# Attention and gated feed-forward on 8 cores: the tiles of p made by GpSimd and, for the late half, by ScalarE, and scores of single query tiles

## The chip, the cores and the metric

The kernel runs on all 8 cores of one Trainium2 chip. Each core takes one of the 8 sequences of the batch and runs the same program; nothing passes between the cores. The metric is the device time in microseconds of the slowest core.

## The reference

The input x is (8, 2048, 1024) in float32; the weights are int32 and are scaled by 1/127.

```python
xn = layernorm(x)                       # over the last axis, eps 1e-5
logp = log_softmax(xn); p = exp(logp)
neg_ent = sum(p * logp, -1)
cross = einsum('bid,bjd->bij', p, logp)
kl = neg_ent[:, :, None] - cross
attn = softmax(-kl, -1)
att = einsum('bij,bjd->bid', attn, xn)
h = silu(xn @ wg.T) * (xn @ wu.T)       # 3072 hidden
out = x + att + h @ wd.T
```

## The kernel before

A core's 2048 tokens are 16 tiles of 128 (`NT`). The softmax over keys needs only `p_i . xn_j - lse_j`, because what belongs to query i alone falls out; so a score is a product of p and xn, and its evacuation is `exp(score - lse_j)`.

**Stage 1, the tiles and the early scores.** For tile k: VectorE takes mean and variance (`stats`, lines 560 to 567), ScalarE makes rstd by Ln and Exp (`rstd`, 483 and 486), VectorE makes -mean*rstd (`neg_mean_rstd`, 572, a scalar_tensor_tensor of two 128x1 tensors). From these GpSimd makes xn in bfloat16 (line 290, 128x1024 from float32), which SP turns by a DMA transposition into `xnT` (271). ScalarE makes e = exp(xn) in float32 in one of two buffers `scr`, with its sum (`exp_tile`, 494); VectorE the reciprocal of the sum and p = e * reciprocal in bfloat16 in one of two buffers `ptile` (`p_tok`, 579 and 586); ScalarE Ln of the reciprocal (`neg_lse`, 501). p of tiles 0 to 7 (`EARLY`) is transposed by TensorE (`transp_p`, 329) and copied from PSUM by VectorE (`evac_pT`, 593); p of tiles 8 to 15 by a DMA transposition that SP issues (265) ahead of that of xn of the next tile. SP loads x five tiles ahead (256).

Each engine has this in one order by hand. In VectorE's loop at step k stand `p_tok(k-1)`, `neg_mean_rstd(k)`, `stats(k+1)` and, up to k = 8, `evac_pT(k-1)`. In ScalarE's: `rstd(k)`, half of the evacuations of the score units of step k-1, `exp_tile(k)`, `neg_lse(k-1)`, the other half. In TensorE's: half of the score units of step k, `transp_p(k-1)`, the other half, and for k = 1, 2, 3 eight matmuls whose result is not used (`warm`, 320; 24 of them stand at the start). `p_tok(t)` for t from 10 on waits until the DMA transposition of tile t-2 has landed, since it writes the same buffer.

A score unit (j, t0, n) is the scores of key tile j with n query tiles from t0: 8 matmuls of n*128 columns (line 344, `score`). `score_units()` lays them out over the steps: for the query groups 0 to 3 and 4 to 7, keys up to k-2 (later k-3, and from step 12 on, by `LATE`, k-4), as pairs of query tiles, or four at once where both pairs are due, with at most `QUARTERS` = 10 query tiles a step. Units are numbered from 0 in that order; there are 41 of them, 18 with two query tiles and 23 with four, 128 quarters together. They take the PSUM banks 0, 1, 6, 7 in turn, so that unit n waits for the evacuation of unit n-4 (`evac_score`, line 512).

**Stage 2, attention.** For each of 16 query tiles, 16 keys times three matmuls (lines 366, 368, 370), and VectorE adds the result to x (600 to 611). The scores of groups 8 to 11 and 12 to 15 (16 units of four each, banks 0 and 1) stand behind the attention of the first and the second four query tiles.

**Stage 3, feed-forward.** Six blocks of 512 hidden rows: gate and up (lines 393, 407), Silu on ScalarE (545), the product on VectorE (643), down (443) and the addition to x (649). GpSimd issues the loads of the weights. The result goes out tile by tile (278).

Of the kernel before, what the change touches and what calls it, by code (L numbers as in the profile page):

```python
# [15 lines left out]
D = 1024  # L16
# [17 lines left out]


WARM = {-1: 24, 1: 8, 2: 8, 3: 8}

LATE = 11

# [3 lines left out]
def score_units():  # L43

    done, at = set(), {}
    for k in range(NT + 2):
        at[k], quarters = [], 0  # L50
        room = QUARTERS if k <= NT else 8 * NT


        keys = NT if k > NT else max(k - 1 - (k > 6) - (k > LATE), 0)
        for t0 in (0, 4):
            for j in range(keys):
                halves = [(j, t, 2) for t in (t0, t0 + 2)
                          if (j, t) not in done and t + 1 <= k - 2]
                if len(halves) == 2:
                    halves = [(j, t0, 4)]  # L60
                for u in halves:
                    if quarters + u[2] <= room:
                        at[k].append(u)
                        quarters += u[2]
                        done.update((j, t) for t in range(u[1], u[1] + u[2], 2))
    return at
# [28 lines left out]
def build_nc():  # L95
# [15 lines left out]
    with contextlib.ExitStack() as ctx:  # L111
# [24 lines left out]
        st_s = sb("st_s", [128, NT], F32)  # L136
        st_rs = sb("st_rs", [128, NT], F32)
        st_nls = sb("st_nls", [128, NT], F32)
        recd = sb("recd", [128, 2], F32)
# [18 lines left out]
        s_rs = sem("recip_sum")  # L158
        s_pc = sem("p_tok")
        s_pTe = sem("pT_ev")  # L160
        s_rec = sem("att_rec")
        s_ate = sem("att_ev")
        s_hact = sem("hact")
        s_acc = sem("out_acc")

        s_xnc = sem("xn_tok")

        s_lnv = sem("lnvar")
        s_rstd = sem("rstd")
        s_exp = sem("exp")  # L170
        s_nls = sem("neg_lse")
        s_m1e = sem("score_ev")
        s_silu = sem("silu")
# [9 lines left out]
        def xs(t):  # L183
            return x_sb[:, t * D:(t + 1) * D]
# [59 lines left out]
        def _(sy):  # L244
# [15 lines left out]
            for t in range(3, 5):  # L260
                load_x(t)
            for k in range(NT + 1):
                if k > EARLY:
                    sy.wait_ge(s_pc, k)
                    sy.dma_start(
                        out=dc_view(pT_gu[:, :], k - 1),
                        in_=p_sl(k - 1, 0, D),
                        transpose=True).then_inc(s_pTd[k - 1], 16)
                if k < NT:
                    sy.wait_ge(s_xnc, k + 1)  # L270
                    sy.dma_start(  # L271
                        out=dc_view(xnT[:, :], k), in_=xtok_sl(k, 0, D),
                        transpose=True).then_inc(s_xnTd[k], 16)
                if k + 5 < NT:
                    load_x(k + 5)
            for tt in range(NT - 1):
                sy.wait_ge(s_acc, (NBLK - 1) * NT + tt + 1)
                sy.dma_start(out=o_r[:, tt, :], in_=xs(tt)).then_inc(s_out, 16)
# [8 lines left out]
        def _(g):  # L287
            for t in range(NT):
                g.wait_ge(s_nmr, t + 1)
                g.tensor_scalar(  # L290
                    out=xtok_sl(t, 0, D), in0=xs(t),
                    scalar1=st_rstd[:, t:t + 1], scalar2=st_nmr[:, t:t + 1],
                    op0=ALU.mult, op1=ALU.add).then_inc(s_xnc, 1)
            for b in range(NBLK):
                o = (b % 2) * 8192
# [184 lines left out]
        def _(a):  # L480
# [8 lines left out]
            def exp_tile(t):  # L489
                a.wait_ge(s_nmr, t + 1)  # L490
                if t >= 2:

                    a.wait_ge(s_pc, t - 1)
                a.activation(e32_sl(t), xs(t), AF.Exp,  # L494
                             bias=st_nmr[:, t:t + 1],
                             scale=st_rstd[:, t:t + 1],
                             accum_out=st_s[:, t:t + 1]).then_inc(s_exp, 1)

            def neg_lse(t):
# [24 lines left out]
            for k in range(NT + 3):  # L524
# [10 lines left out]
                for _u in range(late // 2):  # L535
                    evac_score(n)
                    n += 1
            while n < len(UNITS):
                evac_score(n)
                n += 1  # L540
# [13 lines left out]
        def _(v):  # L554
# [21 lines left out]

            def p_tok(t):
                v.wait_ge(s_exp, t + 1)
                v.reciprocal(st_rs[:, t:t + 1],
                             st_s[:, t:t + 1]).then_inc(s_rs, 1)  # L580
                v.wait_ge(s_rs, t + 1)
                if 2 <= t < EARLY + 2:
                    v.wait_ge(s_pTr, t - 1)
                elif t >= EARLY + 2:
                    v.wait_ge(s_pTd[t - 2], 16)
                v.tensor_scalar(
                    out=p_sl(t, 0, D), in0=e32_sl(t),
                    scalar1=st_rs[:, t:t + 1], scalar2=None,
                    op0=ALU.mult).then_inc(s_pc, 1)

# [31 lines left out]
            for k in range(NT + 1):  # L622
                if k >= 1:
                    p_tok(k - 1)
                if k < NT:
# [3 lines left out]
                if 1 <= k <= EARLY:  # L629
                    evac_pT(k - 1)  # L630
            for ii in range(NT):
                attend_evac(ii)
# [57 lines left out]
```

## Time and profile before

| what | us |
|---|---|
| median of 3 runs | 754.05 |
| the three runs | 749.76, 844.16, 754.05 |
| the profiled execution | 752.38 |
| its span on the slowest core (core 0) | 750.7 |
| spans of the other cores | 747.0 to 748.8 |
| TensorE busy, core 0 | 736.4 (98%) |
| VectorE, ScalarE, GpSimd busy, core 0 | 244.2, 124.6, 29.0 |

The span runs from the first to the last instruction of a core; the time of the execution is 1.7 us longer. PE is TensorE, PEld its weight loads, DVE is VectorE, ACT ScalarE, POOL GpSimd, and SPq and ACTq are DMA issues. A row of the timeline has the start, the duration, engine, line, operation and operands, and in brackets how long the engine sat idle before it and what ended that. Matmuls are pipelined: the duration of a run of them reaches over the start of the next one.

### The profile page before, as it was taken

What the parts mean: (1) busy time and instruction counts of PE and PEld (TensorE: products, weight loads), DVE (VectorE), ACT (ScalarE), POOL (GpSimd) and SP (SyncE); (2) the same over time, 40 slices, a digit from 0 to 9 for tenths busy, and PEclk for the clock granted to TensorE, in tenths of its full rate; (3) what the DMA queues carried; (4) which work ended last, traced back from release to release, by engine and by line L of the source; (5) the groups of instructions that cost most, each with busy time, mean ns of one, the idle gap of its engine ahead of it and who ended that gap; (6) DMA issues with size and microseconds to landing.
All of it is one profiled execution on the core that took longest, in us unless ns stands there. A gap on an engine that the chain in (4) does not pass through costs nothing.

```text
span 750.7 us, 9303 instructions; the slowest of 8 cores (747.0 to 750.7 us)
## 1 busy us (share of the span) xinstructions
PE 736.4 (98%) x3713; PEld 366.2 (49%) x3772; DVE 244.2 (33%) x301; ACT 124.6 (17%) x204; POOL 29.0 (4%) x38
## 2 busy tenths in 40 slices
PE   7998999999999999999999999999999999999997
PEld 3653564664666544444444444444444444444443
DVE  6853020020022111551137211641147111731156
ACT  5866104103100111001110111001110111001100
POOL 2321000000000100000000000000000000000000
PEclk9999999999999999999999999999999999999999
DMA  9997000000510580621024300630042300000037
GB/s 237 248 171 133 1 1 1 1 1 0 92 23 1 89 136 1 103 37 29 1 37 76 58 1 0 113 57 1 0 65 48 56 1 1 0 1 1 1 153 295
DMA packets 33306, 42.58 MB, mean 57 GB/s; under 512 B 26352, under 2 KB 26608, under 8 KB 30960
## 3 DMA queue, kind: packets, MB, share of 16 engines
q0 software_dynamic: 2592, 18.88, 15.2%
q1 hardware_dynamic: 30240, 22.45, 12.5%
q8 instruction: 31, 0.51, 0.3%
q10 hardware_dynamic: 432, 0.66, 0.2%
q14 instruction: 11, 0.09, 0.1%
HBM read 46.17 MB, written 8.39 MB: 73 GB/s over the span
## 4 chain that ended last, share of the span: by engine, by line
PE 93%; DMA 3%; issue 1%; SPq 1%; DVE 1%; POOL 0%; ACT 0%; DVEq 0%; ACTq 0%; POOLq 0%
PE ps L393 22%; PE ps L407 22%; PE ps L443 22%; PE ps L344 12%; PE ps L370 5%; PE ps L366 5%; PE ps L368 5%; DMA pT_gu<-ptile 1%; SPq L271 1%; DMA x_sb<-x 1%; DMA xnT<-xntok 1%; POOL xntok L290 0%; PE ps L329 0%; PE ps L433 0%; DVE st_bn L564 0%
## 5 line engine op out<-in xcount | busy, mean ns | idle before, releaser
L393 PE MATMUL ps<-xnT,pT_gu 128*128 128x512 bf16 x753 | 172.3, 379 | 0.8
L407 PE MATMUL ps<-xnT,pT_gu 128*128 128x512 bf16 x752 | 172.3, 379 | 0.8
L443 PE MATMUL ps<-ex_hd 128*128 128x512 bf16 x745 | 164.2, 379 | 0.8
L643 DVE TENSOR_TENSOR ex_hd<-scr,ps 128x1024 bf16<-128x1024 f32 x48 | 58.6, 1222 | 279.8 <-ACT scr L545 279.8
L649 DVE SCALAR_TENSOR_TENSOR x_sb<-ps,x_sb 128x1024 f32<-128x1024 f32 x95 | 115.8, 1224 | 41.3 <-PE ps L443 41.3
L407 PEld LDWEIGHTS ps<-xnT,pT_gu 128*128 128x128 bf16 x768 | 75.2, 98 | 90.6
L393 PEld LDWEIGHTS ps<-xnT,pT_gu 128*128 128x128 bf16 x768 | 75.1, 98 | 90.5
L443 PEld LDWEIGHTS ps<-ex_hd 128*128 128x128 bf16 x760 | 74.4, 98 | 89.7
L545 ACT ACTIVATE scr<-ps 128x1024 f32<-128x1024 f32 x48 | 49.1, 1023 | 413.5 <-PE ps L407 413.4
L344 PE MATMUL ps<-pT_gu,xnT 128*128 128x512 bf16 (+1 forms) x572 | 113.1, 356 | 3.2 <-ACT ex_hd L512 2.1
L344 PEld LDWEIGHTS ps<-pT_gu,xnT 128*128 128x128 bf16 x584 | 56.9, 98 | 57.5 <-issue 6.1
L370 PE MATMUL ps<-xntok,ex_hd 128*128 128x341 bf16 x256 | 78.9, 308 | 0.0
L366 PE MATMUL ps<-xntok,ex_hd 128*128 128x342 bf16 x256 | 78.9, 308 | 0.0
L368 PE MATMUL ps<-xntok,ex_hd 128*128 128x342 bf16 x256 | 78.9, 308 | 0.0
L512 ACT ACTIVATE ex_hd<-ps,st_nls 128x512 bf16<-128x512 f32 (+1 forms) x73 | 45.0, 631 | 99.0 <-PE ps L344 99.0
L600 DVE RECIPROCAL recd<-ps 128x1 f32<-128x1 f32 x16 | 2.7, 168 | 157.3 <-PE ps L370 157.3
L368 PEld LDWEIGHTS ps<-xntok,ex_hd 128*128 128x128 bf16 x256 | 24.9, 97 | 12.9
L366 PEld LDWEIGHTS ps<-xntok,ex_hd 128*128 128x128 bf16 x256 | 24.9, 97 | 12.9
L370 PEld LDWEIGHTS ps<-xntok,ex_hd 128*128 128x128 bf16 x256 | 24.9, 97 | 12.7
L494 ACT ACTIVATE scr<-x_sb,st_nmr,st_rstd 128x1024 f32<-128x1024 f32 x16 | 19.8, 1239 | 13.0 <-DVE st_nmr L572 13.0
L290 POOL TENSOR_SCALAR xntok<-x_sb,st_rstd,st_nmr 128x1024 bf16<-128x1024 f32 x16 | 19.1, 1194 | 45.4 <-DVE st_nmr L572 45.4
L302 POOL DMA_DIRECT2D pT_gu<-wg x6 | 3.3, 558 | 345.4 <-PE ps L407 217.3
(32 smaller groups left out, 126.7 us busy)
## 6 DMA issues: line engine op xcount, KB each, us to landing
o<-x_sb SPq DMA_DIRECT2D x15, 512.0 KB, 2.8
x_sb<-x SPq DMA_DIRECT2D x14, 512.0 KB, 5.6
pT_gu<-wg POOLq DMA_DIRECT2D x6, 1024.0 KB, 10.4
pT_gu<-wu POOLq DMA_DIRECT2D x6, 1024.0 KB, 16.0
ex_hd<-wd POOLq DMA_DIRECT2D x6, 1024.0 KB, 9.7
x_sb<-x SPq DMA_DIRECT2D x2, 256.0 KB, 4.7
x_sb<-x ACTq DMA_DIRECT2D x2, 256.0 KB, 5.0
xnT<-xntok SPq DMA_TRANSPOSE x16, 5.1
```

The costliest lines, as they stand in the source:

```text
L344: ins = te.matmul(bank(SCORE_BANK[n], nt * 128), xnT_sl(dc, j * 128, 128), pT_sl(dc, t0 * 128, nt * 128), start=(dc == 0), stop=(dc == NDC ...
L366: te.matmul(bank(bk, C3), lhsT, xtok_sl(j, 0, C3), start=st_, stop=sp_)
L368: te.matmul(bank(bk + 1, C3), lhsT, xtok_sl(j, C3, C3), start=st_, stop=sp_)
L370: ins = te.matmul(bank(bk + 2, C3 - 1), lhsT, xtok_sl(j, 2 * C3, C3 - 1), start=st_, stop=sp_)
L393: te.matmul(gate[:, q * 512:(q + 1) * 512], wg_sl(b, dc, hcb), xnT_sl(dc, th * 1024 + q * 512, 512), start=(dc == 0), stop=(dc == NDC - 1))
L407: ins = te.matmul(up[:, q * 512:(q + 1) * 512], wu_sl(b, dc, hcb), xnT_sl(dc, th * 1024 + q * 512, 512), start=(dc == 0), stop=(dc == NDC ...
L443: ins = te.matmul(out[:, q * 512:(q + 1) * 512], hact_sl(hcb, tt * 128, 128), wd_sl(b, hcb, q * 512, 512), start=(hcb == 0), stop=(hcb == ...
L494: a.activation(e32_sl(t), xs(t), AF.Exp, bias=st_nmr[:, t:t + 1], scale=st_rstd[:, t:t + 1], accum_out=st_s[:, t:t + 1]).then_inc(s_exp, 1)
L512: a.activation(ex_sl(sg, j, t0 % 4 * 128, nt * 128), bank(SCORE_BANK[n], nt * 128), AF.Exp, bias=st_nls[:, j:j + 1]).then_inc(s_m1e, 1)
L545: a.activation(e32_sl(idx), unit2((2 * idx) % 4), AF.Silu, scale=S127).then_inc(s_silu, 1)
L643: v.tensor_tensor(out=hact_sl(hcb, th * 1024, 1024), in0=e32_sl(idx), in1=unit2((2 * idx + 1) % 4), op=ALU.mult).then_inc(s_hact, 1)
L649: v.scalar_tensor_tensor(out=xs(tt), in0=unit2(tt % 4), scalar=S127SQ, in1=xs(tt), op0=ALU.mult, op1=ALU.add).then_inc(s_acc, 1)
```

## The change

VectorE's `p_tok` goes. `recip_sum(t)` keeps the reciprocal. For tiles 0 to 7 GpSimd makes p by the same product (with a second operation, an addition of 0) right before xn of the next tile. For tiles 8 to 15 ScalarE makes p afresh from x, as exp(x*rstd + (-mean*rstd) + ln(1/sum)), once the steps of all tiles are through and before the evacuations of the scores of group 8 to 11; the bias `st_pb` is one addition on VectorE, behind the last `neg_lse`. The DMA transpositions of p move on SP behind those of xn. `exp_tile` waits for p only up to tile 9, `p_late` from tile 10 on for the transposition of tile t-2.

In `score_units()` `LATE` goes: keys stay at k-3 to the end. Query tiles 2, 3, 4 and 5 are used singly as they come in (tiles 0, 1 and 6, 7 in pairs as before). There are 49 early units then: 16 with one query tile, 10 with two, 23 with four. Steps 3 to 8 hold 4, 5, 7, 9, 5, 6 query tiles where they held 4, 2, 10, 4, 10, 6; those from 9 on hold as many as before. In units: step 3 units 0 and 1, step 4 units 2 to 5, step 5 units 6 to 9, step 6 units 10 to 15, step 7 units 16 to 20.

```diff
--- before.py
+++ after.py
@@ -33,9 +33,8 @@
 EARLY = 8
 
 
+
 WARM = {-1: 24, 1: 8, 2: 8, 3: 8}
-
-LATE = 11
 
 QUARTERS = 10
 
@@ -50,19 +49,24 @@
         at[k], quarters = [], 0
         room = QUARTERS if k <= NT else 8 * NT
 
-
-        keys = NT if k > NT else max(k - 1 - (k > 6) - (k > LATE), 0)
+        keys = NT if k > NT else max(k - 1 - (k > 6), 0)
         for t0 in (0, 4):
             for j in range(keys):
                 halves = [(j, t, 2) for t in (t0, t0 + 2)
-                          if (j, t) not in done and t + 1 <= k - 2]
+                          if not {(j, t), (j, t + 1)} & done
+                          and t + 1 <= k - 2]
                 if len(halves) == 2:
                     halves = [(j, t0, 4)]
+
+                halves += [(j, t, 1) for t in (t0 + 2 - t0 // 2, t0 + 3 - t0 // 2)
+                           if (j, t) not in done and t <= k - 2
+                           and (j, t // 2 * 2, 2) not in halves
+                           and (j, t0, 4) not in halves]
                 for u in halves:
                     if quarters + u[2] <= room:
                         at[k].append(u)
                         quarters += u[2]
-                        done.update((j, t) for t in range(u[1], u[1] + u[2], 2))
+                        done.update((j, t) for t in range(u[1], u[1] + u[2]))
     return at
 
 
@@ -135,6 +139,7 @@
         st_nmr = sb("st_nmr", [128, NT], F32)
         st_s = sb("st_s", [128, NT], F32)
         st_rs = sb("st_rs", [128, NT], F32)
+        st_pb = sb("st_pb", [128, NT], F32)
         st_nls = sb("st_nls", [128, NT], F32)
         recd = sb("recd", [128, 2], F32)
         ps = ctx.enter_context(nc.psum_tensor("ps", [128, 4096], F32))
@@ -156,19 +161,21 @@
         s_mv = sem("meanvar")
         s_nmr = sem("neg_mean_rstd")
         s_rs = sem("recip_sum")
-        s_pc = sem("p_tok")
         s_pTe = sem("pT_ev")
+        s_pb = sem("p_bias")
         s_rec = sem("att_rec")
         s_ate = sem("att_ev")
         s_hact = sem("hact")
         s_acc = sem("out_acc")
 
         s_xnc = sem("xn_tok")
+        s_pc = sem("p_tok")
 
         s_lnv = sem("lnvar")
         s_rstd = sem("rstd")
         s_exp = sem("exp")
         s_nls = sem("neg_lse")
+        s_pl = sem("p_late")
         s_m1e = sem("score_ev")
         s_silu = sem("silu")
 
@@ -259,20 +266,18 @@
             sy.dma_start(out=sb_id[:, :], in_=id_hbm[:, :]).then_inc(s_id, 16)
             for t in range(3, 5):
                 load_x(t)
-            for k in range(NT + 1):
-                if k > EARLY:
-                    sy.wait_ge(s_pc, k)
-                    sy.dma_start(
-                        out=dc_view(pT_gu[:, :], k - 1),
-                        in_=p_sl(k - 1, 0, D),
-                        transpose=True).then_inc(s_pTd[k - 1], 16)
-                if k < NT:
-                    sy.wait_ge(s_xnc, k + 1)
-                    sy.dma_start(
-                        out=dc_view(xnT[:, :], k), in_=xtok_sl(k, 0, D),
-                        transpose=True).then_inc(s_xnTd[k], 16)
+            for k in range(NT):
+                sy.wait_ge(s_xnc, k + 1)
+                sy.dma_start(
+                    out=dc_view(xnT[:, :], k), in_=xtok_sl(k, 0, D),
+                    transpose=True).then_inc(s_xnTd[k], 16)
                 if k + 5 < NT:
                     load_x(k + 5)
+            for t in range(EARLY, NT):
+                sy.wait_ge(s_pl, t - EARLY + 1)
+                sy.dma_start(
+                    out=dc_view(pT_gu[:, :], t), in_=p_sl(t, 0, D),
+                    transpose=True).then_inc(s_pTd[t], 16)
             for tt in range(NT - 1):
                 sy.wait_ge(s_acc, (NBLK - 1) * NT + tt + 1)
                 sy.dma_start(out=o_r[:, tt, :], in_=xs(tt)).then_inc(s_out, 16)
@@ -285,12 +290,26 @@
 
         @block.gpsimd
         def _(g):
-            for t in range(NT):
+            def xn_tok(t):
                 g.wait_ge(s_nmr, t + 1)
                 g.tensor_scalar(
                     out=xtok_sl(t, 0, D), in0=xs(t),
                     scalar1=st_rstd[:, t:t + 1], scalar2=st_nmr[:, t:t + 1],
                     op0=ALU.mult, op1=ALU.add).then_inc(s_xnc, 1)
+
+            def p_tok(t):
+                g.wait_ge(s_rs, t + 1)
+                if t >= 2:
+                    g.wait_ge(s_pTr, t - 1)
+                g.tensor_scalar(
+                    out=p_sl(t, 0, D), in0=e32_sl(t),
+                    scalar1=st_rs[:, t:t + 1], scalar2=0.0,
+                    op0=ALU.mult, op1=ALU.add).then_inc(s_pc, 1)
+
+            for k in range(NT):
+                if 1 <= k <= EARLY:
+                    p_tok(k - 1)
+                xn_tok(k)
             for b in range(NBLK):
                 o = (b % 2) * 8192
                 rows = slice(b * 128, (b + 1) * 128)
@@ -488,13 +507,23 @@
 
             def exp_tile(t):
                 a.wait_ge(s_nmr, t + 1)
-                if t >= 2:
+                if 2 <= t < EARLY + 2:
 
                     a.wait_ge(s_pc, t - 1)
                 a.activation(e32_sl(t), xs(t), AF.Exp,
                              bias=st_nmr[:, t:t + 1],
                              scale=st_rstd[:, t:t + 1],
                              accum_out=st_s[:, t:t + 1]).then_inc(s_exp, 1)
+
+            def p_late(t):
+
+                if t < EARLY + 2:
+                    a.wait_ge(s_pTr, t - 1)
+                else:
+                    a.wait_ge(s_pTd[t - 2], 16)
+                a.activation(p_sl(t, 0, D), xs(t), AF.Exp,
+                             bias=st_pb[:, t:t + 1],
+                             scale=st_rstd[:, t:t + 1]).then_inc(s_pl, 1)
 
             def neg_lse(t):
                 a.wait_ge(s_rs, t + 1)
@@ -535,6 +564,9 @@
                 for _u in range(late // 2):
                     evac_score(n)
                     n += 1
+            a.wait_ge(s_pb, 1)
+            for t in range(EARLY, NT):
+                p_late(t)
             while n < len(UNITS):
                 evac_score(n)
                 n += 1
@@ -574,19 +606,10 @@
                     scalar=-1.0, in1=st_rstd[:, t:t + 1],
                     op0=ALU.mult, op1=ALU.mult).then_inc(s_nmr, 1)
 
-            def p_tok(t):
+            def recip_sum(t):
                 v.wait_ge(s_exp, t + 1)
                 v.reciprocal(st_rs[:, t:t + 1],
                              st_s[:, t:t + 1]).then_inc(s_rs, 1)
-                v.wait_ge(s_rs, t + 1)
-                if 2 <= t < EARLY + 2:
-                    v.wait_ge(s_pTr, t - 1)
-                elif t >= EARLY + 2:
-                    v.wait_ge(s_pTd[t - 2], 16)
-                v.tensor_scalar(
-                    out=p_sl(t, 0, D), in0=e32_sl(t),
-                    scalar1=st_rs[:, t:t + 1], scalar2=None,
-                    op0=ALU.mult).then_inc(s_pc, 1)
 
             def evac_pT(t):
                 v.wait_ge(s_pTr, t + 1)
@@ -621,13 +644,17 @@
             stats(0)
             for k in range(NT + 1):
                 if k >= 1:
-                    p_tok(k - 1)
+                    recip_sum(k - 1)
                 if k < NT:
                     neg_mean_rstd(k)
                 if k + 1 < NT:
                     stats(k + 1)
                 if 1 <= k <= EARLY:
                     evac_pT(k - 1)
+            v.wait_ge(s_nls, NT)
+            v.tensor_tensor(out=st_pb[:, EARLY:NT], in0=st_nmr[:, EARLY:NT],
+                            in1=st_nls[:, EARLY:NT], op=ALU.add).then_inc(
+                                s_pb, 1)
             for ii in range(NT):
                 attend_evac(ii)
             for b in range(NBLK):
```

## Rows read from the trace of the kernel before

**Rows 1.** The cores: span and mean granted clock.
```profile
core 0: 750.7 us, clock 0.997
...
core 4: 748.4 us, clock 0.997
```

**Rows 2.** Core 0 by stretch: length, busy and count by engine, clock, DMA.
```profile
58.16:65.00 6.84, 4.66 (x14) 1.81 (x16) 4.89 (x12) 6.66 (x15) 3.34 (x3) 0.75 1.01 159
...
80.91:746.00 665.09, 662.35 (x3279) 325.44 (x3330) 199.16 (x192) 73.06 (x82) 9.69 (x18) 1.00 0.20 40
```

**Rows 3.** TensorE's timeline, core 0.
```profile
13.70 0.61 PE L329 MATMUL ps<-sb_id,ptile 128*128 128x128 bf16 x8 [0.81 <-DVE ptile L586]
...
15.87 1.04 PE L344 MATMUL ps<-pT_gu,xnT 128*128 128x256 bf16 x8
...
60.29 20.79 PE L344 MATMUL ps<-pT_gu,xnT 128*128 128x512 bf16 x86 [2.13 <-ACT ex_hd L512]
80.91 0.31 PE L366 MATMUL ps<-xntok,ex_hd 128*128 128x342 bf16 x1
...
109.33 1.02 PE L344 MATMUL ps<-pT_gu,xnT 128*128 128x512 bf16 x4
```

**Rows 4.** TensorE's timeline, core 4.
```profile
12.40 0.61 PE L329 MATMUL ps<-sb_id,ptile 128*128 128x128 bf16 x8 [2.77 <-DVE ptile L586]
...
78.60 0.31 PE L366 MATMUL ps<-xntok,ex_hd 128*128 128x342 bf16 x1
```

**Rows 5.** The chain that ended last, core 0: start, duration, what.
```profile
24.08 0.45 PE ps L329 x8
24.53 0.87 PE ps L344 x8
...
59.57 0.58 ACT ex_hd L512
60.15 0.14 issue
```

**Rows 6.** VectorE's timeline around p of tile 12, core 0.
```profile
57.17 0.75 DVE L586 TENSOR_SCALAR ptile<-scr,st_rs 128x1024 bf16<-128x1024 f32 x1 [4.60 <-DMA pT_gu<-ptile]
57.84 0.15 DVE L572 SCALAR_TENSOR_TENSOR st_nmr<-st_mv,st_rstd 128x1 f32<-128x1 f32 x1
```

**Rows 7.** One period of a tile in the timeline, core 0.
```profile
13.46 0.15 DVE L572 SCALAR_TENSOR_TENSOR st_nmr<-st_mv,st_rstd 128x1 f32<-128x1 f32 x1
13.54 0.69 DVE L560 BATCH_NORM_STATS2 st_bn<-x_sb 128x6 f32<-128x512 f32 x1
...
13.77 1.24 ACT L494 ACTIVATE scr<-x_sb,st_nmr,st_rstd 128x1024 f32<-128x1024 f32 x1 [1.05 <-DVE st_nmr L572]
13.79 1.19 POOL L290 TENSOR_SCALAR xntok<-x_sb,st_rstd,st_nmr 128x1024 bf16<-128x1024 f32 x1 [1.95 <-DVE st_nmr L572]
...
15.04 0.67 DVE L593 COPY pT_gu<-ps 128x1024 bf16<-128x1024 bf16 x1
...
15.63 0.15 DVE L579 RECIPROCAL st_rs<-st_s 128x1 f32<-128x1 f32 x1
...
15.96 0.75 DVE L586 TENSOR_SCALAR ptile<-scr,st_rs 128x1024 bf16<-128x1024 f32 x1 [0.18 <-DVE st_rs L579]
...
16.62 0.15 DVE L572 SCALAR_TENSOR_TENSOR st_nmr<-st_mv,st_rstd 128x1 f32<-128x1 f32 x1
```

**Rows 8.** The DMA transpositions of xn, core 0, to 80 us.
```profile
DMA to landing us min/median/max: 3.3/5.1/7.8
```

**Rows 9.** Timeline of one p transposition; groups by form, to 81 us, core 0.
```profile
31.10 0.61 PE L329 MATMUL ps<-sb_id,ptile 128*128 128x128 bf16 x8
...
31.82 0.69 DVE L593 COPY pT_gu<-ps 128x1024 bf16<-128x1024 bf16 x1 [0.55 <-PE ps L329]
...
L512 ACT ACTIVATE ex_hd<-ps,st_nls 128x512 bf16<-128x512 f32 x22 | 14.9, 683 | 8.3 <-PE ps L344 8.3
...
L512 ACT ACTIVATE ex_hd<-ps,st_nls 128x256 bf16<-128x256 f32 x18 | 7.8, 466 | 0.0
```

## The prediction

> **What bounds the kernel now.** I read the cores first: the profiled execution spans 750.7 us on core 0, and the others lie 2 to 4 us below it [rows 1]. TensorE is busy for 98% of the span, so the second view is the busy time by stage: from 80.91 to 746 us it works 662.35 of 665.09 us at full clock [rows 2]. The change touches nothing there. From the start of attention (line 366) to the end of the span there are 750.7 - 80.91 = 669.8 us on core 0, and 748.4 - 78.60 = 669.8 on core 4 [rows 1, 3, 4]. So span = start of attention + 669.8, and the question is only when attention starts, on the core where it starts last.
>
> Before that start TensorE does 128 quarter units of scores. A unit of two query tiles (8 matmuls of 256 columns) takes 0.87 us and a transposition of a p tile (8 of 128 columns) 0.45 us [rows 5], both about 0.054 us for 128 columns, so a single query tile costs 0.43 us and splitting a unit costs TensorE nothing. The work is 128 x 0.43 = 55.2 us, six transpositions 2.7, and 8 warming matmuls 1.7: 59.6 us from the first score at 15.87 [rows 3]; 75.5 would be its earliest end. Core 0 started attention at 80.91. Its timeline has one large hole, 2.13 us before 60.29, which ended with ScalarE's evacuation [rows 3, 5]. Behind it stands VectorE: `p_tok` of tile 12 sat idle for 4.60 us until the DMA transposition of p had emptied its buffer, and `neg_mean_rstd` of the next tile is queued behind it [rows 6]. Then the clock is at half of full speed for part of the stretch (0.75 over 6.84 us: some 1.7 us lost) [rows 2]. Without both core 0 would have started attention at 80.91 - 2.1 - 1.7 = 77.1. Core 4 has no such hole; it is late for another reason, a late first tile (2.77 us idle before its first transposition) [rows 4]. So the execution shows two kinds of core: an undisturbed one that ends 77.1 to 78.6, and one that pays up to 4 us for the queue of p transpositions.
>
> **The late p (tiles 8 to 15).** VectorE no longer makes them, SP no longer issues their eight transpositions between those of xn, and nothing waits for `ptile` in tiles 10 to 15. The hole of core 0 goes, with what followed it: -3.8 us there, nothing on core 4, which had none. The slowest core then is one like core 4, so of the 3.8 the span would get 80.91 - 78.60 = 2.3 us. What comes back: eight Exp of 128x1024 on ScalarE (1.24 us each [rows 7]) and eight transpositions, once the early scores are evacuated. They come in four pairs (two buffers). A DMA transposition lands 3.3 to 7.8 us after issue, median 5.1 [rows 8]; a pair takes 1.24 + 0.1 + that, so 4.6 to 9.1 us, four pairs 19 to 37. With DMA otherwise idle there I take the short end, some 20 us. Needed are they at the first score of group 8 to 11, 109.33 - 80.91 = 28.4 us after attention starts [rows 3], and ScalarE about 2 us later. Cover: 8 us; cost 0. On SP nothing else waits behind them until the outputs at the end; VectorE's new add waits for the last `neg_lse`, before an attention that takes 7 us to give it work. One key tile less of lag from k = 12 (`LATE` gone) costs nothing as long as xn comes at under 3.5 us a tile, and without p in the queue it does.
>
> **GpSimd's p (tiles 0 to 7).** Now the period of a tile is VectorE's: 16.62 - 13.46 = 3.16 us. In it `neg_mean_rstd` to `reciprocal` is 2.17, to p 0.33, p to the next `neg_mean_rstd` 0.66 [rows 7]. After the change VectorE has `reciprocal` and `neg_mean_rstd` in a row, and GpSimd starts p about 0.33 us after the reciprocal (as it starts xn 0.33 after its releaser) and takes 1.19 for a tensor_scalar of this shape [rows 7]. In nearly every tile the reciprocal is ready before rstd, so `neg_mean_rstd` is issued while GpSimd works on p. The trace never shows that pair side by side: xn always follows it. Its price lies between nothing (0.15 us as now; period then ScalarE's, about 2.7) and the whole of p (it ends after GpSimd does). I take the second: `neg_mean_rstd` reads two tensors of SBUF where all that runs beside GpSimd's xn today (`bn_stats`, 0.69 us [rows 7]) reads one. The period is then 2.17 + 0.33 + 1.19 + 0.05 = 3.74, 0.6 longer than now.
>
> The Trainium skill (SBUF — State Buffer, section "Who interferes with whom") states that a VectorE instruction with two SBUF inputs contends with a GpSimd instruction that reads SBUF, and that the one issued second blocks until the first is done. By that the period is the 3.74; no row here shows it, since the two never meet.
>
> Core 0 in steps, with `neg_mean_rstd` of tile k at 10.95 + 3.74(k - 1) instead of 10.32 + 3.15(k - 1): 10.95, 14.7, 18.4, 22.2, 25.9, 29.6. The transposition of p of tile k - 1 can begin 0.1 after it. Tile 1: 14.8 instead of 13.70; with 0.45 and 8 warming matmuls the first score is at 17.0 (+1.1).
>
> **The single units.** The order of TensorE's queue from there: score 0.87, transposition of tile 2 at 18.5 (0.65 waited), score, warming, two singles, transposition 3, one unit of two to 23.7. Scores use four banks in turn, so unit n waits for ScalarE's evacuation n - 4, and ScalarE has half of these behind the Exp of the next tile. An evacuation takes 0.47 us for 256 columns and 0.68 for 512 [rows 9]; 128 columns are not shown, and lie between 0.19 and 0.47 (I take 0.36, the same slope). Unit 5 waits for the evacuation behind Exp of tile 4 (22.2 + 0.25 + 1.24 + 0.1 + 0.5 = 24.35: 0.65 waited), unit 6 for the next (0.6), unit 8 for that behind Exp of tile 5 (25.9 + 2.15 = 28.05: 1.35 waited). At k = 7 five singles follow six units of k = 6: unit 17 waits for evacuation 13, which is behind Exp of tile 7, `neg_mean_rstd` 7, `reciprocal` 6 and `evac_pT` 5. From the transposition of tile 5 that is 0.72 to `evac_pT` [rows 9], 0.59 to the reciprocal [rows 7], 0.1, 0.25, 1.24, 0.1, 0.36 and 0.14 to TensorE [rows 5] = 3.5, beside TensorE's own 0.45 + 4 x 0.43 = 2.2: 1.3 waited. Against these go some 0.5 us that core 0 now waits near 21 us. Transposition 5 starts at 32.8, unit 17 at 36.3, and 102 quarters and two transpositions remain: 44.0 + 0.9. Attention starts at 81.2, against 77.1 undisturbed: **+4.1**.
>
> **The sum.** On the slowest core, 78.6 - 77.1 = 1.5 us behind core 0 by its start: 81.2 + 1.5 = 82.7, span 752.5. The profiled execution took 752.38 us for a span of 750.7, so 1.7 us lie around it: **754.2 us**, 1.8 over the same execution before, and beside the median of the three runs shown (754.05) level. Its fastest run, 749.76, is about 2.6 below the profiled one: an execution without the hole.
>
> **Rivals.** (a) GpSimd does not hold `neg_mean_rstd` up: it comes when rstd is ready, tile 1 again at 10.32. p of tile 1 is 0.5 later all the same (0.44 longer on GpSimd, and behind nothing), first score 16.4; only unit 17's wait (1.3) and two of 0.25 stay. 16.4 + 59.6 + 1.8 = 77.8, slowest core 79.3 to 79.5: span 749.2, time 751.0. For it: `neg_mean_rstd` has one element for each partition; against it, its two inputs. (b) As (a), and evacuations of 128 columns so short, or Exp 7 so early, that unit 17 waits for nothing: 749.5. Against: the chain before it needs no evacuation but one. (c) The other side, slower: the late p run at the long end of their landing. ScalarE does them in order ahead of every evacuation of group 8 to 11, so from the point where four pairs take more than about 31 us TensorE, two banks ahead, stands still. At 9.1 us a pair it is 6 us: 760; slower by 2% (767.4) only above 11 us a pair, longer than any transposition here. Against: those 7.8 us were under a full DMA load, and after 71 us none is left. (d) The clock: the hole before the first transposition grows from 1.5 to 2.0 us on core 0, and from 2.77 to 3.3 on core 4, and new waits of 1.3 follow. Core 4's clock fell after its 2.77, core 0's after 2.13. Each fall costs up to 1.7: 756 to 758. (e) The change doesn't do what it says, because scores wait for something else anyway: cores of the undisturbed kind would stay at 78.6, 750.1.
>
> **Numbers.** Forecast 50%, (a) 30%, (b) 4%, (c) 3%, (d) on top of the forecast 9%, (e) 4%. The range takes in (a) with its best run and (d): 749.3 to 758. A measurement of this kernel can tell about 2% (15 us) from no change; all cases but the extreme of (c) lie within it, and to be faster by 2% attention would have to start 15 us earlier, before TensorE's 59.6 us of work are done. So faster 1%, same 97%, slower 2%.
>
> **What would show it.** `neg_mean_rstd` of tiles 2 to 5 some 3.7 us apart and longer than 0.15 us or ending with GpSimd's p; first score of core 0 near 17; TensorE waiting for ScalarE's evacuations near 24, 28 and 35 us; no wait of VectorE for `pT_gu<-ptile`; the last late p landed before 103 us with no wait at the first score of group 8 to 11; attention at 81 to 83. I am wrong if the tiles come under 3 us apart (then (a)), if the waits on banks are absent, or if anything after attention's start is longer than 669.8.

## The result and the profile after

The changed kernel takes 752.2 us (median of 22 runs), the one before 750.01 us (median of 22, the three of the table among them). The ratio is 1.0027, 95% interval 1.0021 to 1.0033: about 2 us slower, too little for a verdict of 2%, and clear of noise all the same. The three times of before and the two of the changed kernel that lie above 840 us are executions in which the four cores of a die were granted a lower clock, and the ratio leaves them out. Of the other 19 times of before only one lies above 751.5 us: the 754.05 that was the median of the three. The profiled execution, 752.38, is not among the 22.

The cores after, span and mean granted clock, as in [rows 1]:

```profile
core 0: 748.2 us, clock 0.999
core 1: 750.2 us, clock 0.999
core 2: 748.2 us, clock 0.998
core 3: 750.0 us, clock 0.997
core 4: 750.0 us, clock 0.998
...
core 7: 750.3 us, clock 0.997
```

Again two kinds of core, 748 and 750 us. What sets the kind stands ahead of the change: on cores 1, 3, 4 and 7 the first tile's x lands later (VectorE's first instruction on it starts at 6.4 to 6.8 us instead of 4.3 to 4.7), and its `neg_mean_rstd` comes at 8.8 to 9.2 us instead of 6.7 to 7.0. Core 6 has an early start and ends between the kinds. TensorE's timeline on core 0 (start, duration, and in brackets the idle time before), which answers to [rows 3]:

```profile
10.42 0.61 PE L348 MATMUL ps<-sb_id,ptile 128*128 128x128 bf16 x8 [1.26 <-POOL ptile L304]
...
13.87 0.61 PE L348 MATMUL ps<-sb_id,ptile 128*128 128x128 bf16 x8 [1.12 <-POOL ptile L304]
...
16.04 1.04 PE L363 MATMUL ps<-pT_gu,xnT 128*128 128x256 bf16 x8
...
23.96 0.61 PE L348 MATMUL ps<-sb_id,ptile 128*128 128x128 bf16 x8 [0.25 <-POOL ptile L304]
...
29.29 0.61 PE L348 MATMUL ps<-sb_id,ptile 128*128 128x128 bf16 x8
29.74 1.95 PE L363 MATMUL ps<-pT_gu,xnT 128*128 128x128 bf16 x32
32.80 0.61 PE L363 MATMUL ps<-pT_gu,xnT 128*128 128x128 bf16 x8 [1.11 <-ACT ex_hd L541]
...
77.85 0.31 PE L385 MATMUL ps<-xntok,ex_hd 128*128 128x342 bf16 x1
```

The hole before 60 us is gone on every core. Instead TensorE waits for GpSimd's p of tile 4, and, in the middle of five single units, for an evacuation: unit 17, at 32.80. By the starts of the matmuls the two waits are 0.42 and 1.28 us, the same on all eight cores. (The bracket counts from the modelled end of the last matmul, so it says less.) From the first score to attention it takes 77.85 - 16.04 = 61.81 us. On core 7, the slowest, the answer to [rows 4]:

```profile
18.34 1.04 PE L363 MATMUL ps<-pT_gu,xnT 128*128 128x256 bf16 x8
...
35.09 0.61 PE L363 MATMUL ps<-pT_gu,xnT 128*128 128x128 bf16 x8 [1.11 <-ACT ex_hd L541]
...
80.14 0.31 PE L385 MATMUL ps<-xntok,ex_hd 128*128 128x342 bf16 x1
```

That is 61.80 again. Before, cores 4 and 7 made part of a late first score up. Their granted clock was at half of full speed for 3.4 us ahead of it, so it came 6.25 us after the start of tile 1's `neg_mean_rstd`, where it came 5.55 after it on the early cores; and their waits behind it were 0.34 and 0.45 us, where an early core had 0.95. Cores 1 and 3, late too but at full clock, made nothing up (61.6 us, with 0.64 of waiting at 59.7, and 61.2). Core 4 before, two rows of the same timeline that are not among [rows 4]:

```profile
18.41 1.04 PE L344 MATMUL ps<-pT_gu,xnT 128*128 128x256 bf16 x8
...
24.00 1.91 PE L344 MATMUL ps<-pT_gu,xnT 128*128 128x256 bf16 x16 [0.18 <-DVE pT_gu L593]
```

78.60 - 18.41 = 60.19 us. So from core 4 before to core 7 after, two late cores at half clock, the stretch grew by 1.6 us, on an early one (core 2 before: 60.91) by 0.9. The rest of the span is 750.3 - 80.14 = 670.2 us against 669.8. The matmuls take the same time in both; the 0.4 us lie behind the last of them, up to the landing of the last output, and why they came is open. On the late cores of every kernel below that keeps the pairs the time from the start of the last matmul to the end is 4.5 to 4.6 us, as on cores 4 and 7 before; here it is 4.9 to 5.0. 1.6 + 0.4 = 2.0 us is the measured ratio, in part by luck: the two first scores lie side by side (18.41 and 18.34) because core 4 before had its first `neg_mean_rstd` at 9.53 us, and core 7 after at 9.06.

Where the wait of 1.28 comes from stands in one stretch of core 7's timeline, answering to [rows 7]:

```profile
31.59 0.61 PE L348 MATMUL ps<-sb_id,ptile 128*128 128x128 bf16 x8
...
32.30 0.69 DVE L616 COPY pT_gu<-ps 128x1024 bf16<-128x1024 bf16 x1 [3.00 <-PE ps L348]
32.91 0.15 DVE L611 RECIPROCAL st_rs<-st_s 128x1 f32<-128x1 f32 x1
32.98 0.14 DVE L604 SCALAR_TENSOR_TENSOR st_nmr<-st_mv,st_rstd 128x1 f32<-128x1 f32 x1
...
33.27 1.24 ACT L513 ACTIVATE scr<-x_sb,st_nmr,st_rstd 128x1024 f32<-128x1024 f32 x1 [1.00 <-DVE st_nmr L604]
33.30 1.11 POOL L304 TENSOR_SCALAR ptile<-scr,st_rs 128x1024 bf16<-128x1024 f32 x1 [3.04 <-DVE st_nmr L604]
...
34.61 0.86 ACT L541 ACTIVATE ex_hd<-ps,st_nls 128x128 bf16<-128x128 f32 x3
```

The reader follows one chain: p of tile 5 transposed, copied out, the reciprocal of tile 6, -mean*rstd of tile 7, its Exp, and only then the evacuation that frees unit 17's bank: 35.09 - 31.59 = 3.50 us, beside 2.2 us of matmuls. `neg_mean_rstd` takes 0.14 us there and is in front of GpSimd's p.

### The profile page after: what moved, and what is told of

It reads as the page before. It is cut to its first block, busy times and chain, and to the rows that moved or that the text cites. A ratio compares the mean times of both kernels' runs of the same rounds, so it can differ in the third digit from the quotient of the medians.

```text
span 750.3 us, 9519 instructions; the slowest of 8 cores (748.2 to 750.3 us)
## 1 busy us (share of the span) xinstructions
PE 739.0 (98%) x3836; PEld 367.8 (49%) x3836; DVE 233.9 (31%) x286; ACT 135.7 (18%) x220; POOL 37.8 (5%) x46
## 4 chain that ended last, share of the span: by engine, by line
PE 97%; DMA 1%; issue 1%; DVE 0%; POOL 0%; ACT 0%; DVEq 0%; ACTq 0%; POOLq 0%
PE ps L412 22%; PE ps L426 22%; PE ps L462 22%; PE ps L363 14%; PE ps L389 5%; PE ps L387 5%; PE ps L385 5%; PE ps L339 1%; DMA x_sb<-x 1%; PE ps L348 1%; POOL ptile L304 0%; PE ps L452 0%; DVE st_bn L596 0%; DVE x_sb L682 0%; DVE st_mv L599 0%
## 5 line engine op out<-in xcount | busy, mean ns | idle before, releaser
L363 PE MATMUL ps<-pT_gu,xnT 128*128 128x512 bf16 (+2 forms) x648 | 112.6, 334 | 1.1 <-ACT ex_hd L541 1.1
L541 ACT ACTIVATE ex_hd<-ps,st_nls 128x512 bf16<-128x512 f32 (+2 forms) x81 | 46.8, 593 | 85.7 <-PE ps L363 85.7
```

The source lines that it names most:

```text
L363: ins = te.matmul(bank(SCORE_BANK[n], nt * 128), xnT_sl(dc, j * 128, 128), pT_sl(dc, t0 * 128, nt * 128), start=(dc == 0), stop=(dc == NDC ...
L541: a.activation(ex_sl(sg, j, t0 % 4 * 128, nt * 128), bank(SCORE_BANK[n], nt * 128), AF.Exp, bias=st_nls[:, j:j + 1]).then_inc(s_m1e, 1)
```

## The experiments

Each was compared with the kernel before on the same chip, over 5 to 12 runs of its own. In the text "interval" is the 95% interval of the ratio, and the **stretch** is first score to start of attention on an early core. Theory S: the single units cost the time. Theory G: GpSimd's p. Theory L: late p and the missing lag change nothing in the usual run. Theory C: the clock.

### The old order of scores: `pairs_order`

```diff
-(score_units() with single query tiles)
+(score_units() of before, with LATE = 11)
```

> The changed kernel with the order of scores of before (pairs, LATE kept). Theory S (the single units cost the time, by unit 17's wait of 1.28 us and 0.2 of pitch): that wait is gone, attention starts 60.3 to 60.9 us after the first score instead of 61.8, time 0.9 to 1.5 us under the changed kernel, ratio to before about 1.001. Theory G (GpSimd's slower p costs it): attention still 61.8 after the first score, ratio 1.0025 or more.

Ratio 1.0010 (interval 1.0001 to 1.0020), median 750.48 us. Core 3's TensorE:

```profile
16.14 1.04 PE L360 MATMUL ps<-pT_gu,xnT 128*128 128x256 bf16 x8
...
20.54 0.61 PE L345 MATMUL ps<-sb_id,ptile 128*128 128x128 bf16 x8 [0.28 <-POOL ptile L301]
...
76.71 0.31 PE L382 MATMUL ps<-xntok,ex_hd 128*128 128x342 bf16 x1
```

A stretch of 60.57, and no wait near 31 us. Theory S holds for 1.2 of the 2 us. GpSimd's p is still waited for, 0.45 us before transposition 3 (counted, as the other waits in this text, by the starts of the matmuls).

### The new order alone: `singles_only`

```diff
-(score_units() of before, with LATE = 11)
+(score_units() with single query tiles)
```
(in the kernel before)

> The kernel before with nothing but the new order of scores; p on VectorE, late p transposed between those of xn. Theory S: the wait for ScalarE near 31 us is here too, of 1.3 us or more because p on VectorE lengthens the chain to Exp of tile 7; ratio to before 1.0015 to 1.003. Theory G: TensorE has no such wait, ratio 1.000 to 1.0005. VectorE's waits for the transposition of p at tiles 10 to 12 remain in both.

Ratio 1.0056 (1.0044 to 1.0069), 754.51 us: worse than the whole change, and above what either theory said. Core 3's TensorE:

```profile
16.05 1.04 PE L349 MATMUL ps<-pT_gu,xnT 128*128 128x256 bf16 x8
...
25.64 4.95 PE L349 MATMUL ps<-pT_gu,xnT 128*128 128x128 bf16 x40 [1.15 <-ACT ex_hd L517]
...
34.87 0.61 PE L349 MATMUL ps<-pT_gu,xnT 128*128 128x128 bf16 x8 [2.05 <-ACT ex_hd L517]
...
79.92 0.31 PE L371 MATMUL ps<-xntok,ex_hd 128*128 128x342 bf16 x1
```

The stretch is 63.87. There are two waits for a bank, 1.32 and 2.22 us by the starts of the matmuls. On four cores (0, 1, 4 and 6) the clock then falls to half at 34 to 36 us, right behind the longer wait, and their stretch is 65.3 to 65.5 us: part of this ratio is the clock.

### p of tiles 0 to 7 on VectorE again: `dve_p`

```diff
+                if t < EARLY:
+                    v.wait_ge(s_rs, t + 1)
+                    if t >= 2:
+                        v.wait_ge(s_pTr, t - 1)
+                    v.tensor_scalar(out=p_sl(t, 0, D), in0=e32_sl(t), ...)
```
(in `recip_sum` of the changed kernel; GpSimd's `p_tok` goes)

> The changed kernel with p of tiles 0 to 7 on VectorE again; single units and late p stay. If GpSimd's p is what keeps the cost of the single units down, the waits of 1.3 near 24 us and 2.2 near 33 us are here as in the kernel with the new order alone, attention starts 63.9 us or more after the first score, ratio 1.005 to 1.006. If what lengthened the waits there was the p transpositions of the late half on SP, the ratio is 1.0027 or less.

Ratio 1.0050 (1.0037 to 1.0063), stretch 63.87, waits 1.31 and 2.22 on core 3. So it is GpSimd's p that lowers the cost of the single units, not the place of the late transpositions. Core 3's VectorE:

```profile
31.88 0.15 DVE L600 RECIPROCAL st_rs<-st_s 128x1 f32<-128x1 f32 x1
32.21 0.75 DVE L606 TENSOR_SCALAR ptile<-scr,st_rs 128x1024 bf16<-128x1024 f32 x1 [0.18 <-DVE st_rs L600]
32.88 0.15 DVE L593 SCALAR_TENSOR_TENSOR st_nmr<-st_mv,st_rstd 128x1 f32<-128x1 f32 x1
```

The reciprocal is followed by `neg_mean_rstd` after 1.00 us instead of 0.07. The difference, 0.93, is that of the two waits, 2.22 - 1.28.

### The late p alone: `late_only`

```diff
-                    (transposition of p of tile k - 1 on SP, ahead of xn's)
+            (all eight behind those of xn; p_late on ScalarE)
```
(in the kernel before: pairs, LATE and VectorE's early p stay)

> The kernel before with nothing but p of tiles 8 to 15 made by ScalarE after all tiles and its transpositions moved behind. Theory L (the late p costs nothing and only removes the rare hole before 60 us): ratio 0.9985 to 1.0000, the fast runs closer together than those of before (749.4 to 754.1), no wait of VectorE for pT. Rival: the eight Exp in front of the evacuations of group 8 to 11 or the missing lag cost something: ratio above 1.001.

Ratio 1.0001 (0.9992 to 1.0010), 749.78 us. No core waits near 60 us, and the stretch is 60.9 on the early cores, as before. Theory L holds for the late p: they cost nothing, and the removal of the hole moves no median. That the hole is rare in the kernel before is read from the spread of its times; one execution of it was profiled. The missing lag isn't in this experiment, which keeps `LATE`: for it speaks that in the changed kernel TensorE of no core waits for anything between 36 us and attention. The transpositions of late p in the changed kernel, core 7 (DMA issue to landing):

```profile
L278 SPq DMA_TRANSPOSE pT_gu<-ptile x8: 1217/1246/1818, 82.4 to 98.1; - x8
...
DMA to landing us min/median/max: 3.1/3.1/3.4
```

The last was issued at 98.1, so it landed by 101.5; the first score of group 8 to 11 is at 108.34 on that core, and nothing waits.

### GpSimd's p alone: `gp_only`

```diff
-            def p_tok(t): (VectorE, every tile)
+            def p_tok(t): (GpSimd, tiles 0 to 7; VectorE from 8 on)
```
(in the kernel before)

> The kernel before with nothing but GpSimd making p of tiles 0 to 7; pairs, and late p on VectorE as before. If GpSimd's p costs what the pair of runs with and without it gave (first score some 0.4 us later, attention 60.6 instead of 60.9 us after it), the ratio is 1.000 to 1.0015, and tile 1's neg_mean_rstd takes 0.55 to 0.66 us. Rival: it costs more here, because no late p has moved out of the way: above 1.002.

Ratio 1.0016 (1.0006 to 1.0026). The stretch is 60.65, and `neg_mean_rstd` takes up to 0.65 us. It is just above the 1.0015 that was expected, and the interval overlaps that of `pairs_order`. Its eight times fall in two groups, four at 750.3 to 750.7 us and four at 751.8 to 752.1; the profile is of the first, and what makes the second is open. GpSimd's p costs 0.5 to 1 us: not in the stretch, which gets 0.25 shorter, but ahead of it, because p of tile 0 and 1 comes later (first score 6.33 us after the start of tile 1's `neg_mean_rstd`, instead of 5.55).

### Six banks for the first units: `ring6`

```diff
-SCORE_BANK = [(0, 1, 6, 7)[n % 4] if n < NEARLY else n % 2
+SCORE_BANK = [(0, 1, 2, 3, 6, 7)[n % 6] if n < 24 else
+              (0, 1, 6, 7)[n % 4] if n < NEARLY else n % 2
```

> The changed kernel, where the first 24 score units take six PSUM banks in turn instead of four, so that unit n waits for evacuation n - 6. Theory S: unit 17's wait of 1.28 us is gone (evacuation 11 is ahead of Exp of tile 7), attention starts some 60.5 us after the first score, ratio to before 1.000 to 1.0012. Rival (the wait is not for a bank but for something else of tile 7): 61.8 us and 1.0027 as in the changed kernel.

Ratio 1.0010 (1.0001 to 1.0019). Core 2's TensorE:

```profile
16.18 1.04 PE L364 MATMUL ps<-pT_gu,xnT 128*128 128x256 bf16 x8
...
29.78 2.40 PE L364 MATMUL ps<-pT_gu,xnT 128*128 128x128 bf16 x40
32.41 0.61 PE L349 MATMUL ps<-sb_id,ptile 128*128 128x128 bf16 x8 [0.23 <-POOL ptile L305]
...
77.01 0.31 PE L386 MATMUL ps<-xntok,ex_hd 128*128 128x342 bf16 x1
```

The five single units (x40) run through, where four (x32) ended in the wait. TensorE now waits for the next thing on the same chain, GpSimd's p of tile 6, for 0.40 us instead of 1.28. The stretch is 60.83. The wait was for a bank, and it is what theory S costs.

### `neg_mean_rstd` with one tensor input: `one_input`

```diff
-                v.scalar_tensor_tensor(
+                v.tensor_scalar(
                     out=st_nmr[:, t:t + 1], in0=st_mv[:, 2 * t:2 * t + 1],
-                    scalar=-1.0, in1=st_rstd[:, t:t + 1],
+                    scalar1=st_rstd[:, t:t + 1], scalar2=-1.0,
```

> The changed kernel, where neg_mean_rstd is a tensor_scalar with rstd as its scalar instead of a scalar_tensor_tensor of two tensors. Theory (VectorE's two inputs are held up by GpSimd's p): for tile 1 it takes 0.15 us instead of 0.56 to 0.66, Exp of tile 1 starts some 0.5 us sooner, the first score 0.2 to 0.5 sooner, ratio lower by 0.0003 to 0.0006. Rival (the 0.66 has another cause, such as the wait for rstd): it stays at 0.5 or more.

In the changed kernel tile 1's runs beside GpSimd's p on every core, for 0.55 to 0.66 us. Here core 7, VectorE and then GpSimd:

```profile
11.54 0.66 DVE L604 SCALAR_TENSOR_TENSOR st_nmr<-st_mv,st_rstd 128x1 f32<-128x1 f32 x1 [0.63 <-ACT st_rstd L505]
...
11.08 1.11 POOL L304 TENSOR_SCALAR ptile<-scr,st_rs 128x1024 bf16<-128x1024 f32 x1 [0.48 <-DVE st_rs L611]
```

It ends at 12.20, GpSimd's p at 12.19. With one input, core 0 of the experiment:

```profile
11.85 0.21 DVE L604 TENSOR_SCALAR st_nmr<-st_mv,st_rstd 128x1 f32<-128x1 f32 x1 [0.60 <-ACT st_rstd L505]
...
11.42 1.12 POOL L304 TENSOR_SCALAR ptile<-scr,st_rs 128x1024 bf16<-128x1024 f32 x1 [0.47 <-DVE st_rs L611]
```

It starts and ends inside GpSimd's p, on all eight cores. The hold-up is real and belongs to the second input. On the three cores whose clock stayed up (4, 6 and 7) the first score comes 6.02 us after this instruction starts, instead of 6.32; on the other five the clock fell to half ahead of it, and it comes after 6.7 to 6.9. The price of the hold-up is small: ratio 1.0024 (1.0014 to 1.0033), not to be told from the changed kernel's 1.0027.

### The forecast's order, forced: `evac_between`

```diff
                 if k >= 1:
                     recip_sum(k - 1)
+                if 2 <= k <= EARLY + 1:
+                    evac_pT(k - 2)
                 if k < NT:
                     neg_mean_rstd(k)
...
-                if 1 <= k <= EARLY:
-                    evac_pT(k - 1)
```

> The changed kernel with evac_pT of the tile before moved between reciprocal and neg_mean_rstd on VectorE, so that neg_mean_rstd is issued while GpSimd works on p in every tile to 8, as the forecast had it. If GpSimd holds it up each time, it takes 0.6 to 0.8 us in tiles 2 to 8 instead of 0.15, tiles come 3.3 to 3.8 us apart, and the ratio is 1.004 to 1.007. Rival (the hold-up is peculiar to tile 1): 0.15 us in all of them.

Core 5, VectorE and then GpSimd:

```profile
20.70 0.16 DVE L611 RECIPROCAL st_rs<-st_s 128x1 f32<-128x1 f32 x1 [0.49 <-ACT scr L513]
20.81 0.69 DVE L616 COPY pT_gu<-ps 128x1024 bf16<-128x1024 bf16 x1
21.42 0.80 DVE L604 SCALAR_TENSOR_TENSOR st_nmr<-st_mv,st_rstd 128x1 f32<-128x1 f32 x1
...
21.10 1.11 POOL L304 TENSOR_SCALAR ptile<-scr,st_rs 128x1024 bf16<-128x1024 f32 x1 [1.03 <-DVE st_rs L611]
```

`neg_mean_rstd` ends at 22.22, p at 22.21. It takes 0.69 (0.56 on one core), 0.80 and 0.80 us in tiles 2 to 4, and 0.41 to 0.58 and 0.33 in tiles 5 and 6, where it is issued later in p; from tile 7 on it is 0.15. Tiles 1 to 6 come 2.9 to 3.5 us apart, so even here not 3.74. TensorE's waits on core 0 are 0.34, 0.98 and 1.21 us for evacuations, where the changed kernel's are 0.42 and 1.28; the stretch is 62.55 instead of 61.81, and the first score comes 0.26 us sooner after `neg_mean_rstd` of tile 1. The ratio is 1.0030 (1.0020 to 1.0041), under the 1.004 that was expected and not to be told from 1.0027. Even forced in five more tiles, the mechanism costs some 0.5 us.

### Eight more warming matmuls: `warm32`

```diff
-WARM = {-1: 24, 1: 8, 2: 8, 3: 8}
+WARM = {-1: 32, 1: 8, 2: 8, 3: 8}
```

> The changed kernel with 32 warming matmuls at the start instead of 24 (1.7 us more work in the hole before the first transposition). Theory C (part of the loss is the clock, which falls to half on cores whose hole is longest): at most one core in eight has a half-speed stretch before 20 us instead of three, first scores of cores with x in time at 16 to 17, the slowest core 0.7 to 1.5 us faster, ratio 1.000 to 1.0015. Rival: the slow cores are slow because their x arrives late, and the ratio stays 1.0027.

Windows from 8 to 20 us, core 7 (PE, PEld, DVE, ACT, POOL, then the granted clock), first of the changed kernel, then of this one:

```profile
8.00:20.00 12.00, 8.69 (x56) 4.91 (x55) 8.55 (x22) 8.20 (x22) 7.91 (x7) 0.86 1.08 257
```

```profile
8.00:20.00 12.00, 10.58 (x75) 5.96 (x74) 8.80 (x22) 8.43 (x22) 8.07 (x7) 1.00 1.15 268
```

The clock stays at 2.4 GHz there on all eight cores, where it fell to 1.2 on three. The first scores of cores 1, 3, 4 and 7 still come at 17.4 to 17.7 us, because their x is late. Ratio 1.0037 (1.0024 to 1.0049): no gain. Theory C is refuted as the cause of the 2 us: in the changed kernel core 1, whose clock never fell, spans 750.2 us like cores 3, 4 and 7, whose clock did. What the experiment can't say is what the clock alone would give back, since four cores (3, 4, 5 and 7) waited 0.2 to 0.9 us for xn near 28 us, and why they did is open.

### Six banks, and no warming behind the first score: `ring6_nowarm3`

```diff
-WARM = {-1: 24, 1: 8, 2: 8, 3: 8}
+WARM = {-1: 24, 1: 8, 2: 8}
```
(on top of `ring6`)

> As the one with six banks, and the eight warming matmuls of step 3, which stand behind the first score, left out. If TensorE has enough of single units by then, their 1.7 us come off: attention 58.8 to 59.5 us after the first score, ratio 0.998 to 0.999. Rival: TensorE waits for tiles instead (transposition 3, xnT of tile 2 and 3), and a clock that falls costs it: no faster than six banks alone, ratio 1.000 to 1.002.

Ratio 1.0030 (1.0018 to 1.0041): the rival, and slower than its 1.002. Core 1's TensorE:

```profile
19.18 1.05 PE L364 MATMUL ps<-pT_gu,xnT 128*128 128x128 bf16 x16 [0.47 <-DVE pT_gu L617]
20.70 0.61 PE L349 MATMUL ps<-sb_id,ptile 128*128 128x128 bf16 x8 [0.47 <-POOL ptile L305]
...
27.58 2.78 PE L364 MATMUL ps<-pT_gu,xnT 128*128 128x512 bf16 x24 [1.03 <-DMA xnT<-xntok]
```

TensorE has nothing to do in the time set free: it waits for the copy of p, for p, and for xn by DMA (1.2 us on this core, up to 2.1 on others). No clock fell in these waits. Up to 28 us the tiles set the pace, not TensorE.

### The best of both: `mix`

```diff
+                if t < 2:
+                    (p of tiles 0 and 1 on VectorE, in recip_sum)
-                if 1 <= k <= EARLY:
+                if 3 <= k <= EARLY:
                     p_tok(k - 1)
```
(on top of `pairs_order`)

> Pairs, late p on ScalarE, p of tiles 0 and 1 on VectorE and of tiles 2 to 7 on GpSimd. The first score is as early as before (5.5 us after neg_mean_rstd of tile 1 starts, instead of 6.3), and attention starts 60.5 to 60.9 us after it: ratio 0.9990 to 1.0002, at best under the kernel before by what a measurement can barely tell. Rival: the earlier first score is given back as waits for xnT or p of tiles 2 and 3, ratio 1.0005 or more.

Ratio 0.9997 (0.9988 to 1.0005), median 749.83, its 11 runs between 749.4 and 750.22. It is faster than the changed kernel and level with the one before. The first score is earlier, but TensorE waits 0.71 us for GpSimd's first p, that of tile 2, so the stretch is 60.83: the rival's wait, without its ratio. It has no run like 754.05, which in so few runs proves nothing.

## Why the prediction was wrong

**The base.** The step that failed first is the credit for the hole. The text took the profiled execution of before, with its hole on core 0, as the usual one, and credited the change with 2.3 us for its removal. In the usual run there is no such hole: `late_only` gives 1.0001. The size of this term is 0. So 754.2 stood level with the median shown (754.05), and the kernel was measured 0.27% slower. In its own terms the forecast is an undisturbed 78.6 + 669.8 + 1.7 = 750.1 us and a change of +4.1. Measured, by the medians, are 750.0 and +2.2: the undisturbed base was right and not used as the base, and +4.1 was nearly twice too large. The sum against the profiled execution, +1.8 us, is near the measured change only because these two errors offset one another. That is luck.

**GpSimd's p in the way of `neg_mean_rstd`.** The mechanism is there (0.55 to 0.66 us in tile 1, its end that of p, 0.21 with one input), as the Trainium skill states it (SBUF — State Buffer, section "Who interferes with whom": two SBUF inputs against a GpSimd read, the later one blocks). By that rule the trace agrees wherever the two meet. The step that made +4.1 too large is "in nearly every tile the reciprocal is ready before rstd". Only in tile 1 is it so by enough. In tile 2 `neg_mean_rstd` starts 0.28 us behind the reciprocal, just ahead of GpSimd's p. From tile 3 on VectorE sits in `evac_pT` until TensorE has transposed; by then rstd is ready, and reciprocal and `neg_mean_rstd` are issued 0.07 us apart, ahead of p. The period of 3.74 us didn't come; tiles 1 to 4 are 2.7 to 3.5 us apart on core 0. The first score is at 16.04 instead of 17.0, and attention there starts at 77.85 instead of 81.2. Rival (a) had 77.8, and its waits: 1.3 and two of 0.25, measured 1.28 and 0.42. Its condition, that GpSimd holds nothing up, failed in tile 1, and its time was 751.0, since it too had the late cores start attention at 79.3 to 79.5 us and not at 80.14, and nothing longer behind it.

**The single units.** Unit 17's wait was forecast with its chain as 3.5 us and 1.3 of wait, and measured 3.50 and 1.28. `ring6` shows that it is the bank. The waits of unit 5, 6 and 8 (2.6 us together) belonged to the tile period that didn't come. In their place stands one of 0.42 us for GpSimd's p of tile 4. "Splitting a unit costs TensorE nothing" missed not quite 0.2 us: 8 matmuls of 128 columns in a row are 0.444 us and half a pair 0.435.

**GpSimd's p otherwise.** It was priced only by its delay. That it takes 0.93 us out of the chain to the next Exp, and so lowers what single units cost (the whole change is at 1.0050 without it, at 1.0027 with it), was not seen. The parts don't add up singly: late p 0, GpSimd's p +0.0010 to +0.0016, single units +0.0050 on VectorE's p and +0.0017 on GpSimd's.

**The late p.** Forecast at 0 with 8 us of cover. Four pairs ran from 81.05 to 101, 20 us, and 7 were left. Landing at 3.1 us was at the short end, as chosen. Rival (c) is excluded.

**The late core.** The 1.5 us between an early and a late core were carried over unchanged. They were read from core 4, whose 0.7 us of half clock ahead of the first score came back as shorter waits. After, cores 4 and 7 lose 0.4 to 0.5 us so (first score 6.80 to 6.89 us after `neg_mean_rstd` of tile 1 starts, on core 1 at full clock 6.42), and nothing comes back: the waits are 0.42 and 1.28 us on every core. That a late TensorE now makes the tiles late, through `evac_pT` in front of `neg_mean_rstd`, fits the rows (tiles 2 and 3 are 3.1 us apart on cores 4 and 7, 2.7 on core 1), and no experiment tests it. This is why 0.9 us on an early core became 1.6 on these.

**Behind the start of attention.** The prediction named it as a sign of being wrong if anything there took longer than 669.8 us. It took 670.2 on core 7, 0.4 of the 2 us, behind the last matmul, and its cause is open. The clock falls of rival (d) didn't come behind the waits of 1.28 us in the profiled execution.

## What to carry to other kernels

In a ring of four banks, unit n waits for evacuation n - 4, wherever that stands in the queue of the engine that makes it. When many small units replace few large ones, ask which evacuation each waits for, and what stands ahead of that on its engine: here a 1.24 us Exp that itself waited for the transposition just issued. And a hole in one profiled run is worth its frequency times its size: look at the spread of the runs before crediting its removal.

## What the runs showed of the hardware

A 128x1 scalar_tensor_tensor with two SBUF inputs took 0.14 to 0.16 us alone and up to 0.81 when it started inside a GpSimd tensor_scalar of 1.11 us, each time to within 0.01 us of that one's end. The same product as a tensor_scalar took 0.19 to 0.22, alone and beside it. GpSimd's p with one constant in place of a second pointer took 1.11 us where xn takes 1.19. In the profiled execution of the changed kernel the first scores of cores that run the same program lie up to 2.3 us apart (16.04 to 18.34), mostly by when their first x is there.
